# A chain of two transformer layers: fp16 parts for a projection, merged weights, shared mean products, other load and projection orders

**Profile.** How to read it: one execution, slowest core, us unless ns; L and a number is a source line. 1 busy time by engine, 2 the same in 40 slices (tenths; PEclk the granted TensorE clock), 3 DMA queues, 4 the chain that set the end, 5 groups by cost and what they waited for, 6 DMA issues and landing times. The chain is left out here.

```text
span 2665.8 us, 47249 instructions
## 1 busy us (share of the span) xinstructions
PE 2329.5 (87%) x19972; PEld 1119.5 (42%) x19972; DVE 1252.9 (47%) x2641; ACT 941.0 (35%) x1643; POOL 740.9 (28%) x744
## 2 busy tenths in 40 slices
PE   7999979999789999997699977888578888888866
PEld 3444434555334444443355533444234444444333
DVE  2332242111343333321477771444398888888712
ACT  1111121111211111100567750222247777777730
POOL 0110011222343333333243430222334344343400
PEclk9999989999899999998899988989789999999988
DMA  7010011100331111002412222331465544554232
GB/s 272 32 64 32 16 40 36 36 17 16 120 87 40 40 40 40 16 17 71 139 62 88 88 95 79 128 128 62 102 143 80 81 67 64 77 79 76 34 101 95
DMA packets 129108, 193.30 MB, mean 73 GB/s; under 512 B 42176, under 2 KB 64320, under 8 KB 127232
## 3 DMA queue, kind: packets, MB, share of 16 engines
q1 hardware_dynamic: 126784, 186.08, 26.4%
q10 hardware_dynamic: 2112, 4.19, 0.4%
HBM read 129.94 MB, written 60.29 MB: 71 GB/s over the span
## 5 line engine op out<-in xcount | busy, mean ns | idle before, releaser
L928 PE MATMUL c_ps_c<-conv_in,c_wT 128*128 128x512 f16 x2304 | 510.5, 382 | 2.5 <-DVE c_wT L1096 2.5
L2354 DVE TENSOR_REDUCE f_chunk_max<-f_ps_a 128x64 f32<-128x1024 f32 x320 | 319.6, 1033 | 63.5 <-PE f_ps_a L2098 41.4
L928 PEld LDWEIGHTS c_ps_c<-conv_in,c_wT 128*128 128x128 f16 x2304 | 223.1, 98 | 281.1 <-issue 16.3
L2225 ACT ACTIVATE f_probs<-f_ps_s 128x512 f32<-128x512 f32 x576 | 305.5, 602 | 98.8 <-PE f_ps_s L2137 46.3
L2098 PE MATMUL f_ps_a<-f_ka,f_qa 128*32 128x512 bf16 (+3 forms) x3072 | 199.2, 338 | 59.5 <-DVE f_chunk_max L2354 26.2
L2129 PE MATMUL f_ps_s<-f_qs,f_ks 128*32 128x512 bf16 x2304 | 208.4, 383 | 23.2 <-ACT f_qs L2216 14.6
L1369 ACT ACTIVATE d_probs<-d_ps_s,d_shift 128x512 f32<-128x512 f32 (+3 forms) x384 | 196.4, 583 | 82.6 <-PE d_ps_s L1308 72.2
L2151 PE MATMUL f_ps_o<-f_probs,f_v 128*32 128x512 f32 (+3 forms) x1536 | 150.7, 490 | 25.8 <-ACT f_probs L2225 25.7
L551 PE MATMUL b_ps<-b_xb,b_wT 128*128 128x512 f32 x320 | 140.8, 599 | 18.0 <-ACTq L55 18.0
L1303 PE MATMUL d_ps_s<-conv_in 128*64 128x512 f16 (+3 forms) x768 | 125.6, 329 | 26.9 <-DMA d_temp<-in_key_temp 26.9
L2098 PEld LDWEIGHTS f_ps_a<-f_ka,f_qa 128*32 128x32 bf16 x3072 | 71.2, 97 | 181.0 <-DVE f_chunk_max L2354 68.1
(11 more groups left out here) (263 smaller groups left out, 3696.1 us busy)
## 6 DMA issues: line engine op xcount, KB each, us to landing
f_qa<-qk SPq DMA_DIRECT2D x96, 128.0 KB, 3.6
f_qs<-qk SPq DMA_DIRECT2D x96, 128.0 KB, 4.5
conv_in<-in_x SPq DMA_DIRECT2D x8, 1024.0 KB, 12.1
conv_in<-q_parts SPq DMA_DIRECT2D x8, 1024.0 KB, 5.1
o0T<-d_stage SPq DMA_DIRECT2D x16, 512.0 KB, 2.9
conv_in<-o0T SPq DMA_DIRECT2D x4, 2048.0 KB, 10.0
qk<-e_part SPq DMA_DIRECT2D x12, 640.0 KB, 4.9
rows<-in_qc_w SPq DMA_DIRECT2D x4, 1536.0 KB, 6.7
```

What stands on the lines that cost most here:

```text
L928: last = pe.matmul(ps_c[n % 2][:], wT[m % 2][:, w, i * TAPS + a, :], conv_in[:, x, i, b, h * CH + a:h * CH + a + CH], start=(i == 0 and a ...
L2225: act.activation(probs[m % HELD][:, :, at:at + P], bank_of["s", i, n][:].rearrange("p (h n) -> p h n", n=P), ACT.Exp, scale=HD1 ** -0.5).t ...
L2354: dve.tensor_reduce(chunk_max[:, qt - 2, :, at:at + w // CHUNK], src.rearrange("p h (c k) -> p h c k", k=CHUNK), AX.X, ALU.max).then_inc(a ...
```

**Timings so far.**

- median of 3 runs: 2670.96 us (2670.59 to 2674.22)
- profiled execution, its own time: 2667.57 us
- profiled execution, span: 2665.8 us
- granted TensorE clock, mean: 0.951
- TensorE matmul busy (PE): 2329.5 us (87%)
- VectorE (DVE), ScalarE (ACT), GpSimd (POOL) busy: 1252.9, 941.0, 740.9 us

**Task.**

```python
# first feed-forward part (gate stage)
x_latent   = hidden @ fc1_w
expert_out = x_latent @ expert_w
moe_out    = expert_out * sum(routing_weights)
routed_out = moe_out @ fc2_w
gate       = layernorm(relu(hidden @ up_w)**2 @ down_w + routed_out)
...
# first attention (projection stage and later)
q, k, v = split(x @ w_qkv.T)                 # 1024, 256, 256 columns
q_mean, k_mean = mean over heads of q, of k
q = conv1d(conv1d(q, qc1), qc2) + 0.5 * k_mean
k = conv1d(conv1d(k, kc1), kc2) + 0.5 * q_mean
...                                          # norm, rotation, causal softmax attention
x1 = x + gate * (out @ w_o.T)                # middle stage, then the second layer's
qk, v1, gate1 = projections of layernorm(x1) # projections and its gate
...                                          # second attention with a choice of keys
y = x1 + gate1 * (o1 @ wo.T)                 # last stage
```

**Patch.** Gate stage: the expert weights times `fc2` are computed once, in the first chunk, and kept (`routed`); every chunk then multiplies `latent` by them, instead of by `expert` and then by `fc2`. Projection stage: the query projection of chunks two to four is done in three products of fp16 parts (high x high, low x high, high x low) instead of one fp32 product; the parts of the weights are made by ScalarE and VectorE during the first chunk's convolutions, those of the tokens a chunk ahead, in space lent by `rows0`, whose own load moves behind the last chunk's query units. The query mean product is a unit of its own, once per chunk, and is added to both key tiles when they are taken. Middle stage: two sets of input buffers, loaded a chunk earlier, and the projection of chunk c + 2 stands between the rest of chunk c and its gate products. Last stage: the heads of a later chunk have a semaphore of their own and are loaded as soon as the transposes have read the buffer.

```diff
@@ gate_phase
-        UNITS = MI + ML + 1 + ML
+        UNITS = MI + ML + 1
+        def units(c):
+            return UNITS + (ML if c == 0 else 0)
...
-            sp.dma_start(expert[:], dram["expert_w"]...
+            sp.dma_start(expert[:], dram["expert_wT"]...
...
                         for k in range(ML):
-                            last = pe.matmul(out[:], expert[:, k, m * P:(m + 1) * P], latent[:, k, :],
+                            last = pe.matmul(out[:], expert[:, k, m * P:(m + 1) * P], fc2[:, k, :],
                                              start=(k == 0), stop=(k == ML - 1))
...
                     for k in range(ML):
-                        last = pe.matmul(ps_r[t % 2][:], mixed[:, k, t * P:(t + 1) * P], fc2[:, k, :],
+                        last = pe.matmul(ps_r[t % 2][:], latent[:, k, t * P:(t + 1) * P], routed[:, k, :],
@@ project_phase
-        UNITS, RING = MQ + MK + MQ + MK + 2 + 1 + MK, 5
+        UNITS, RING = MQ + MK + MQ + MK + 2 + 2 + MK, 5
+        ACT_UNITS = [*range(0, M1, 2), M1]
+        DVE_UNITS = [*range(1, M1, 2), K20, K20 + 1]
+        PIECES_W = KD * HALVES
+        BEHIND = 2
+        PARTS = ((0, 0), (1, 0), (0, 1))
+        lent = rows0[:].rearrange("p b o -> p (b o)")
+        x_parts = lent[:, 0:KD * CH].bitcast(FP16).rearrange("p (a k n) -> p a k n", a=2, k=KD)
+        def w_whole(i):
+            return wT[:, i // HALVES, (i % HALVES) * CH:(i % HALVES + 1) * CH]
+        def w_part(part, i):
+            at = (KD + i) * CH
+            space = lent[:, at:at + CH] if i < BEHIND else w_whole(i - BEHIND)
+            return space.bitcast(FP16)[:, part * CH:(part + 1) * CH]
+        def split_w_high(act, i):
+            act.wait_ge(w_scaled, 2)
+            act.wait_ge(mean_summed, 2 * KD)
+            if i >= BEHIND:
+                act.wait_ge(w_low, i - BEHIND + 1)
+            act.activation(w_part(0, i), w_whole(i), ACT.Identity, scale=w_scale[:, 0:1]).then_inc(w_high, 1)
+        def split_w_low(dve, i):
+            dve.wait_ge(w_high, i + 1)
+            dve.scalar_tensor_tensor(w_part(1, i), w_whole(i), w_scale[:, 0:1], w_part(0, i), ALU.mult, ALU.subtract).then_inc(w_low, 1)
+        def split_x_high(act, n, k):
+            act.wait_ge(x_loaded[n % 2], 16 * (n // 2 + 1))
+            act.activation(x_parts[:, 0, k, :], xb[n % 2][:, k, 1:], ACT.Copy).then_inc(x_high, 1)
+        def split_x_low(dve, n, k):
+            dve.wait_ge(x_high, (n - 1) * KD + k + 1)
+            dve.tensor_tensor(x_parts[:, 1, k, :], xb[n % 2][:, k, 1:], x_parts[:, 0, k, :], ALU.subtract).then_inc(x_low, 1)
...
-            sp.dma_start(rows0[:].rearrange("p b o -> p (b o)"), dram["qc2_w"][0]).then_inc(rows0_loaded, 16)
+                    if 2 * b + h == NCH - 1:
+                        sp.wait_ge(made, (NCH - 1) * UNITS + K0)
+                        sp.dma_start(lent, dram["qc2_w"][0]).then_inc(rows0_loaded, 16)
...
-                if u < C0:
+                if n > 0 and u < K0:
+                    if u == 0:
+                        pe.wait_ge(x_low, KD * n)
+                        if n == 1:
+                            pe.wait_ge(w_low, PIECES_W)
+                    half_at, col = divmod(u * P, CH)
+                    for k in range(KD):
+                        for i, (wp, xp) in enumerate(PARTS):
+                            last = pe.matmul(out[:], w_part(wp, k * HALVES + half_at)[:, col:col + P], x_parts[:, xp, k, :],
+                                             start=(k == i == 0), stop=(k == KD - 1 and i == len(PARTS) - 1))
+                elif u < C0:
...
-                elif u == M0:
+                elif u in (M0, M1):
...
-                        last = pe.matmul(out[:], meanT[:, 0, k, :], x[:, k, 1:], ...)
+                        last = pe.matmul(out[:], meanT[:, u - M0, k, :], x[:, k, 1:], ...)
                 else:
                     o = u - K20
-                    for k in range(KD):
-                        pe.matmul(out[:], meanT[:, 1, k, :], x[:, k, 1:], start=(k == 0), stop=False)
...
+            if u == M1:
+                engine.wait_ge(*taken(n - 1, K20 + 1))
+                return engine.activation(q_mean[:], src[:], ACT.Copy)
...
+            if u >= K20:
+                engine.wait_ge(*taken(n, M1))
+                m = MQ + MK + u - K20
+                return engine.scalar_tensor_tensor(stage[3 + u - K20][:], src[:], bias[:, m:m + 1], q_mean[:], ALU.add, ALU.add)
...
+                    for u in ACT_UNITS:
                         take(act, b, h, u).then_inc(took_act, 1)
+                        if n + 1 < NCH and u in range(K0, K0 + 2 * KD, 2):
+                            split_x_high(act, n + 1, (u - K0) // 2)
+                        if n == 0 and u in range(C0 + 4, C0 + 4 + PIECES_W, 2):
+                            split_w_high(act, u - C0 - 4)
+                            split_w_high(act, u - C0 - 3)
...
+                    for u in DVE_UNITS:
                         take(dve, b, h, u).then_inc(took_dve, 1)
+                        if n + 1 < NCH and u in range(K0 + 1, K0 + 1 + 2 * KD, 2):
+                            split_x_low(dve, n + 1, (u - K0 - 1) // 2)
+                        if n == 0 and u in range(C0 + 5, C0 + 5 + PIECES_W, 2):
+                            split_w_low(dve, u - C0 - 5)
+                            split_w_low(dve, u - C0 - 4)
@@ middle_phase (gates(c) is the end of rest(c) before, from its wait for wT_ready; o_in, g_in, x_in and loaded are now pairs, taken by c % 2)
+            load(sp, 1)
             store_x1(0)
-            load(sp, 1)
+            load(sp, 2)
             for c in range(NCH - 2):
                 store_x1(c + 1)
-                load(sp, c + 2)
+                if c + 3 < NCH:
+                    load(sp, c + 3)
                 store_rest(c)
...
             project(0)
+            project(1)
             for c in range(NCH - 1):
-                project(c + 1)
                 rest(c)
+                if c + 2 < NCH:
+                    project(c + 2)
+                gates(c)
             rest(NCH - 1)
+            gates(NCH - 1)
@@ finish_phase (load_heads counts on heads_loaded, the g and x loads on loaded)
             for i in range(NCH // 2 - 1):
                 for u in range(2):
+                    sp.wait_ge(t_done, KO * (2 * i + u + 1))
+                    inputs.load_heads(sp, 2 * i + 2 + u, u)
+                for u in range(2):
                     store(2 * i + u, u)
                     inputs.load(sp, 2 * i + 2 + u, u)
-                    inputs.load_heads(sp, 2 * i + 2 + u, u)
...
             def turn(i, u):
-                pe.wait_ge(loaded[u], 48 * (i + 1))
+                pe.wait_ge(inputs.heads_loaded[u], 16 * (i + 1))
...
-                    dve.wait_ge(loaded[u], 48 * (i + 1))
+                    dve.wait_ge(loaded[u], 32 * (i + 1))
```

More of the change, by code:

```diff
@@ L84, in gate_phase @@
         latent = sb("latent", [P, ML, CH])
-        mixed = sb("mixed", [P, ML, CH])
+        routed = sb("routed", [P, ML, D])
         logits = sb("logits", [P, TT, NE])
@@ L132, in gate_phase, with before @@
         LAST_DVE = 2
-        UNITS = MI + ML + 1 + ML
+        UNITS = MI + ML + 1
+        def before(c):
+            return UNITS * c + (ML if c > 0 else 0)
+        def units(c):
+            return UNITS + (ML if c == 0 else 0)
         x_rows = dram["x"].rearrange("(c t p) d -> c p t d", t=TT, p=P)
@@ L144, in _ @@
             sp.dma_start(gate[:], dram["gate_w"].rearrange("(k p) n -> p k n", p=P)).then_inc(w_loaded, 16)
-            sp.dma_start(expert[:], dram["expert_w"].rearrange("(k p) n -> p k n", p=P)).then_inc(w_loaded, 16)
+            sp.dma_start(expert[:], dram["expert_wT"].rearrange("(k p) n -> p k n", p=P)).then_inc(w_loaded, 16)
             sp.dma_start(down, dram["down_w"].rearrange("(k p) n -> p k n", p=P)).then_inc(w2_loaded, 16)
@@ L180, in _ @@
                 pe.wait_ge(xnT_ready, (c + 1) * KD)
-                for u in range(UNITS):
+                for u in range(units(c)):
                     out = ps_m[u % 2]
-                    pe.wait_ge(m_free, c * UNITS + u + 1)
+                    pe.wait_ge(m_free, before(c) + u + 1)
                     if u >= MI + ML + 1:
-                        pe.wait_ge(m_free, c * UNITS + ML + 2)
+                        pe.wait_ge(w2_loaded, 64)
                     if u < MI + ML:
@@ L210, in _ @@
                     if t == 0:
-                        pe.wait_ge(m_free, (c + 1) * UNITS + 2)
+                        pe.wait_ge(m_free, before(c + 1) + 2)
                     for k in range(ML):
-                        last = pe.matmul(ps_r[t % 2][:], mixed[:, k, t * P:(t + 1) * P], fc2[:, k, :],
+                        last = pe.matmul(ps_r[t % 2][:], latent[:, k, t * P:(t + 1) * P], routed[:, k, :],
                                          start=(k == 0), stop=(k == ML - 1))
@@ L228, in products @@
             def products(c):
-                for u in range(UNITS):
```

(109 more changed lines are left out.)

**Predicted.** TensorE was taken to set the pace in all four changed places. Gate 10, query products 20, mean products 14, splits -9, middle 26 and last 30 sum to 91 us, from 2671 to 2580 us; the range was called narrow, without numbers.

**After the run.** New time over old: 0.965, so faster.

The kernel takes 2577.95 us (median of four runs, 2569.96 to 2582.77) where before took 2670.78 us (four runs): 92.8 us less, ratio 0.965 with a 95% interval of 0.9622 to 0.9678. The profiled execution's own time is 2578.39 us, its span 2576.6 us. TensorE is busy for 2285.4 us, and the mean granted clock is 0.957.

The account below looks back on a forecast made before the run.

Parts of the forecast that it names:

- The last stage, forecast 30 us: Last stage: both TensorE waits for heads, 14.51 and 14.50 us, go and the transposes behind them run warm: 30 us.
- The middle stage, forecast 26: Middle stage: the 17.11 us load wait goes, waits before gate products are filled, less about 2 us each for banks: 26 us.
- The projection stage, forecast 25: Projection stage: 20 us saved on query products and 14 us on mean products, less 9 us for splitting weights and tokens.
- 20 us for query products of fp16 parts: Projection stage, three chunks: 96 fp16 products, 21 us per chunk, replace 27.6 us of fp32 query tiles, saving 3 x 6.5 us.
- 14 us for a mean product that is shared: Projection stage: one of the two mean products, 3.4 us, goes in each of four chunks.
- 9 us for making the parts: Projection stage: ScalarE and VectorE splits between convolutions cost 7 us in the first chunk, 1 us in each next two.
- The gate stage, forecast 10: Gate stage: four products per token chunk go, about 3.4 us from start to start, in chunks two to four: 10 us.
- The way to a slower end: Splits block the convolutions in every chunk and the granted clock falls some 4%, costing 93 us: about 2690 us; no chance given.

**Why the prediction was right.**

**The cause.** The time fell by 92.8 us (2670.78 to 2577.95) because TensorE sets the pace in the four stages that changed, and it lost both waits and work there. The larger part is waits: three waits for late loads (17.1 us in the middle stage, 14.5 and 14.5 us in the last) and 7.6 us of two waits of some 7 us before gate products, together 53.7 us, with products behind them that ran slow; these two stages gave 30.6 and 33.3 us. The smaller part is products: 24.9 us in the projection stage and 10 us in the gate stage where the clock is the same. The forecast was 91 us less, 2580 us. The stages are read from one profiled execution of each kernel, whose spans differ by 89.2 us.

**The last stage, forecast 30 us, measured 33.3.** The forecast had 29 us of waits and 1 us for products behind them that run warm. The waits were right. The clock was worth more: the two groups of transposes behind the waits took 3.67 and 3.27 us at first and 1.91 us afterwards, 3.1 us in all; the projection behind the first wait and the first transposes of the stage gained 0.4 us each. With the loads put back behind the store, but first of the three, TensorE waited 9.4 us twice, the stage took 24.5 us more and the kernel was 17 us slower than the change (ratio to before 0.9714 against 0.965). So the gain came mainly from issuing the load when its buffer is free, and for a third from its place ahead of two other loads.

**The middle stage, forecast 26, measured 30.6.** The forecast was the 17.1 us wait for a load and two waits before gate products, less 2 us each for banks that come free later. The waits were nearly right: 17.1 us went, and the 6.3 and 7.1 us became waits for banks of 2.5 and 3.3 us, 24.7 us in all. What the forecast left out was the clock: the two projections around the load wait took 29.7 and 30.2 us before and 57.0 together after, and the gate products, two groups in each of two chunks, 1.9 to 2.0 us instead of 3.8, together 10 us; against this, the half projections behind the bank waits took 15.7 us instead of 13.9, 3.6 us back. With the old order and the early loads the stage took 309.1 us where the change takes 299 to 301 and before took 331.2, so the early loads are worth 22 us and the order 9 to 10.

**The projection stage, forecast 25, measured 24.9.** The forecast was 20 us for query products of fp16 parts and 14 us for a mean product that is shared, less 9 us for making the parts. An fp32 product of 128 x 512 cost 34.53 / 40 = 0.863 us, an fp16 one 0.216 us. That is a factor of 4.0, so three fp16 products take three quarters of an fp32 one: 20.7 us per chunk instead of 27.6, so 20.7 us in three chunks. The Trainium skill (FP8 and Floating Point Precision, TensorE Precision Notes) says that true FP32 takes four passes through the array, high and low parts each with each. This trace agrees with that count, and the change leaves the pass of the two low parts out. The price was 9.3 us: 6.6 us in the first chunk (89.8 us, where 86.6 less the shared mean's 3.4 was due) and 1.5 and 1.2 us in the next two. In the first chunk VectorE works without a break from 389.5 to 419.4 us on parts, sums and convolutions, and TensorE waits for it, up to 4.07 us at a time. With fp32 query products and no parts that chunk took 82.9 us and the stage 312.9 instead of 302; so the shared mean alone is worth 327.2 - 312.9 = 14.3 us.

**The gate stage, forecast 10, measured 2.7 in the profiled execution.** The forecast was four fp32 products less in each of three chunks. The products went as forecast; the clock took 8.5 us back in that execution and only 1.7 us before. Within or right behind the block of narrow gate-logits products (128 x 8, 3.6 us at full clock) the granted clock fell to half (0.50, 1.2 GHz of 2.4) for some microseconds, and the 16 wide records there took up to 9.7 us instead of 7.1. Four more executions with the same stage took 344.1 to 345.2 us, each with a single slow group, in the second or the third chunk; the old stage, put back alone, lost 5.1 us in the same way and took 352.8 us without it, against 343. So the merge is worth 10 us, and the first profiled execution was an unlucky one. The Trainium skill (TensorE: Matmul & The Clock Gate, Part 1) says that the clock has these two states while one or two cores of a die are busy. It also says there that the number of slow matmuls at a kernel's start differs between runs of one kernel. These five executions of one stage (344 to 352 us) show the two levels, and such a difference in the middle of a kernel.

**The way to a slower end** that the forecast named, splits blocking every chunk and a clock lower by 4%, about 2690 us, did not come. The splits cost 9.3 us, and the mean granted clock went from 0.951 up to 0.957: half-clock stretches went together with the waits, as the shorter transposes and gate products show. Of the 110 us by which that end lay above the forecast only 93 us, the clock's, were worked out; the 17 us left for the splits had no working.

The total came nearer than its terms, and that is luck: 4.6 and 3.3 us too little in the middle and last stage stand against 7.3 us too much in the gate stage and 2.3 us that the untouched stages took longer.

**What to carry to other kernels.**

Where one engine sets the pace, cut the timeline at the barriers and price each part of a change by stage; each of the four stages came out within 8 us of its forecast here. A load belongs where its buffer becomes free, not behind a store that waits for the whole iteration. A wait on TensorE can cost more than its length, since what follows it may run at half clock: here the products behind each wait for a load ran 1.4 to some 2.6 us longer than without it. A stage that is off by some microseconds should be measured a second time and its granted clock read before the change is blamed.

**What the runs showed of the hardware.**

TensorE's clock can fall to half without any wait: the granted clock was 0.50 in a microsecond in which TensorE was busy throughout. This came within or right behind a block of 32 narrow products (128 x 8, 3.6 us, back to back) in some chunks and not in others: three of four in one execution, one of four in another of the same kernel. What decides between them is not shown. With the block cut into pieces of 0.95 us between wide products no such stretch was seen in the one execution that was profiled, but the pieces cost about 0.8 us in each of three chunks, so the stage gained nothing (345.6 us against 344.1 to 345.2).

A 1 MB load that was first of three issued together, right behind a store, was there 7.5 us after its issue and left TensorE waiting 9.4 us; third of three, it was there 10.9 us after its issue and the wait was 14.5 us.
